# A flamingo block on one core: experts' half steps, the first batch's residual and norm, and values in column halves

**Profile.** How to read it: one execution, slowest core, us unless ns; L and a number is a source line. 1 busy time by engine, 2 the same in 40 slices (tenths; PEclk the granted TensorE clock), 3 DMA queues, 4 the chain that set the end, 5 groups by cost and what they waited for, 6 DMA issues and landing times.

```text
span 1201.5 us, 17644 instructions
## 1 busy us (share of the span) xinstructions
PE 1043.4 (87%) x6700; PEld 610.0 (51%) x6700; DVE 745.6 (62%) x1556; ACT 541.1 (45%) x1059; POOL 233.0 (19%) x250
## 2 busy tenths in 40 slices
PE   5988888988998898888899889888889888889898
PEld 4445646653443564655343466565434356456433
DVE  6647375387855738448775755736785674763567
ACT  4364454534544355444353447443535334535222
POOL 1314032220003205032000412303100140322200
PEclk9899999999999999999999999999999999999879
DMA  8220000001121000000212000000111200000022
GB/s 240 50 37 1 1 1 1 1 1 56 47 59 30 1 2 1 1 1 3 68 49 44 27 1 1 2 1 0 38 46 55 35 1 1 1 1 1 1 90 62
DMA packets 60868, 31.72 MB, mean 26 GB/s; under 512 B 38189, under 2 KB 51184, under 8 KB 60784
## 3 DMA queue, kind: packets, MB, share of 16 engines
q1 hardware_dynamic: 59684, 30.42, 9.5%
q10 hardware_dynamic: 972, 0.16, 0.1%
q0 software_dynamic: 128, 0.01, 0.0%
HBM read 28.02 MB, written 2.36 MB: 25 GB/s over the span
## 4 chain that ended last, share of the span: by engine, by line
PE 64%; DVE 21%; ACT 11%; issue 4%; DMA 0%; SPq 0%; DVEq 0%; ACTq 0%
PE bank L1194 5%; PE bank L1187 4%; PE bank L1008 4%; PE bank L896 4%; PE bank L1081 4%; PE bank L1200 4%; PE bank L994 3%; PE bank L811 3%; PE bank L968 3%; PE bank L1039 3%; DVE mx L1848 2%; PE bank L1009 2%; PE bank L710 2%; PE bank L660 2%; PE bank L796 2%
## 5 line engine op out<-in xcount | busy, mean ns | idle before, releaser
L593 POOL TENSOR_TENSOR arena<-arena,rot 128x256 f32<-128x256 f32 x64 | 53.2, 832 | 561.3 <-ACT arena L1397 561.3
L1706 DVE TENSOR_REDUCE mx<-bank 128x2 f32<-128x512 f32 x128 | 81.7, 683 | 29.0 <-PE bank L768 28.5
L1349 ACT ACTIVATE PT<-bank 128x512 f32<-128x512 f32 x128 | 69.5, 595 | 65.7 <-PE bank L796 65.6
L896 PE MATMUL bank<-w_qkv,hT 128*128 128x512 f32 x192 | 88.7, 601 | 7.7 <-DVE hT L1734 5.1
L1522 ACT ACTIVATE arena<-bank,vhalf 128x512 f32<-128x512 f32 (+1 forms) x68 | 46.8, 688 | 104.5 <-PE bank L1187 104.5
L710 PE MATMUL bank<-cf 128*128 128x512 f32 x176 | 88.6, 609 | 0.0
L2041 DVE SCALAR_TENSOR_TENSOR arena<-bank,vcol,wb 128x512 f32<-128x512 f32 x64 | 48.0, 749 | 65.4 <-ACT arena L1522 54.3
L1454 ACT ACTIVATE PT<-bank 128x320 f32<-128x320 f32 x128 | 48.8, 433 | 64.9 <-PE bank L994 64.9
L1194 PE MATMUL bank<-nT,w_u 128*128 128x512 f32 x128 | 73.4, 657 | 1.9 <-DVE arena L2055 1.9
L1848 DVE TENSOR_REDUCE mx<-bank 128x2 f32<-128x384 f32 (+1 forms) x96 | 53.2, 597 | 33.7 <-PE bank L968 33.7
L1861 DVE RECIPROCAL rsum<-bank 128x4 f32<-128x4 f32 x64 | 11.5, 180 | 99.3 <-PE bank L1022 98.5
(11 more groups left out here) (238 smaller groups left out, 2194.9 us busy)
## 6 DMA issues: line engine op xcount, KB each, us to landing
wb<-w_dram SPq DMA_DIRECT2D x128, 128.0 KB, 2.9
w_qkv<-in_L_ffn_wqkv SPq DMA_DIRECT2D x2, 768.0 KB
x_tok<-in_x SPq DMA_DIRECT2D x4, 256.0 KB, 3.0
c_tok<-in_ctx SPq DMA_DIRECT2D x4, 256.0 KB, 3.3
order_dram<-att SPq DMA_DIRECT2D x16, 64.0 KB, 4.1
x_tok<-order_dram SPq DMA_DIRECT2D x8, 128.0 KB, 2.1
out<-o_out SPq DMA_DIRECT2D x4, 256.0 KB, 2.3
w<-in_L_ffn_w SPq DMA_DIRECT2D x2, 341.0 KB
```

Source lines behind the costliest of these rows:

```text
L593: nc.gpsimd.tensor_tensor(qk_s[:, m, :, 0:h2], qk[:, m, :, h2:LD], tab[:, :, 0:h2].to_broadcast([128, LH, h2]), ALU.mult)
L896: mm(bank[proj[n % 6]][:, :], hT[:, :, :].rearrange("p b n -> p (b n)")[:, 128 * t:128 * t + 128], w_qkv[:, l, INNER * part:INNER * part + ...
L1349: A(PT[:, n % 4, :, :].rearrange("p a b -> p (a b)"), bank[5 + n % 2][:, :], ACT.Exp, scale=float(DH) ** -0.5).then_inc(s_a_exp, 1)
L1706: V.tensor_reduce(mx[:, t, 8 * e + 2 * pp:8 * e + 2 * pp + 2], bank[3 + e][:, :].rearrange("p (a k) -> p a k", a=2), AX_X, ALU.max).then_i ...
```

**Old kernel.**

| | before |
|---|---|
| median of 3 runs | 1203.59 us (1202.55 to 1213.24) |
| the profiled execution | 1203.48 us |
| its span | 1201.5 us |
| mean granted TensorE clock | 0.979 |
| busy: PE (matmul) / PEld (weight load) | 1043.4 us (87%) / 610.0 us (51%) |
| busy: DVE (VectorE) / ACT (ScalarE) / POOL (GpSimd) | 745.6 us (62%) / 541.1 us (45%) / 233.0 us (19%) |
| chain that ended last | PE 64%, DVE 21%, ACT 11%, issue 4% |

**Reference program.**

```
# first attention (q from the layer-normed x, k and v from the context)
attn = softmax(einsum('bhqd,bhkd->bhqk', qh, kh) / sqrt(8))
att  = einsum('bhqk,bhkd->bhqd', attn, vh)
return att.reshape(b, s, d)        # heads and tokens reordered: x = x + tanh(g) * this
...
# local attention, per layer
h = shift_token(x)
q, k, v = split(h @ wqkv, 3)       # 8 heads of 64
q, k = rotary_xpos(l2norm(q) * qs, l2norm(k) * ksc)
sim  = where(mask, -max, einsum('bhwid,bhwjd->bhwij', q * 8.0, k))
o    = einsum('bhwij,bhwjd->bhwid', softmax(sim), v)
x    = x + o @ wo
x    = x + (a * gelu(g)) @ w2 + b2 # a, g = split(layernorm(shift_token(x)) @ w1 + b1)
...
# experts, per token, over the layer-normed x: E = 32 of I = 64, weights from the top 8,
# and a shared expert: sum_e w_e * (silu(n @ Wg_e) * (n @ Wu_e)) @ Wd_e
```

**Patch.** Three things are changed together. The loop of the first attention takes 9 + s + s // 4 half steps by round s instead of 9 + s, so that six remain behind it. The residual and norm of the first sequence are put among those six; the final residual of the turn before moves behind that norm on VectorE, and its transposes and copies behind the first tile's projections on TensorE and ScalarE; the store of the first sequence's heads goes ahead of the last expert weights on the DMA queue. In the local attention the ones column goes away: two heads' values fill the two column halves of the array (64 output partitions each), and for each four heads a product with 32 columns of ones gives the sums, in the second half of the odd group's bank; copies, transposes and quotients follow that layout, and the exponentials have eight buffers instead of four.

```diff
--- before.py
+++ after.py
@@ -116,6 +116,10 @@
             PER_TURN[s.num] = per_turn
             return s
 
+        def reached(s):
+
+            return 9 + s + s // 4
+
         def until(step):
 
             done = [0]
@@ -210,7 +214,7 @@
         qk_ss = sb("qk_ss", [128, 2 * T, LH])
         qk_lg = sb("qk_lg", [128, 2 * T, LH])
         qk_in = sb("qk_in", [128, 2 * T, LH])
-        lv = sb("lv", [128, T, LH, LD + 1])
+        lv = sb("lv", [128, T, LH, LD])
         top = sb("top", [128, T, TOPK])
         tsum, tinv = sb("tsum", [128, T]), sb("tinv", [128, T])
         wb = sb("wb", [128, WB, TOK])
@@ -249,6 +253,11 @@
         o_tok = part(8192, 2048).rearrange("p (t h d) -> p t h d", t=T, h=LH)
         oT = part(10240, 2048).rearrange("p (c n) -> p c n", c=4)
         gel, hid = (part(4608 + 1536 * n, 1536).rearrange("p (c n) -> p c n", c=len(HCH)) for n in range(2))
+        def probs(n):
+
+            n = n % 8
+            return PT[:, n, :, :].rearrange("p a b -> p (a b)")[:, 0:320] if n < 4 else part(320 * (n - 4), 320)
+
         lkT = part(0, 2048, arena2).rearrange("p (c n) -> p c n", c=4)
 
         OUTER = H * DH * DH
@@ -369,7 +378,7 @@
         s_l_values = sem("s_l_values", 16)
         s_l_values_out = sem("s_l_values_out", 16)
         s_l_values_turned = sem("s_l_values_turned", 16)
-        s_l_reciprocal = sem("s_l_reciprocal", 16)
+        s_l_reciprocal = sem("s_l_reciprocal", 8)
         s_l_normalised = sem("s_l_normalised", 16)
         s_l_heads_turned = sem("s_l_heads_turned", 8)
         s_l_heads_out = sem("s_l_heads_out", 8)
@@ -509,10 +518,10 @@
                     if i > 0:
                         for n in ((4, 5, 6), (7, 8), (9, 10), (11, 12))[t]:
                             turns[i - 1]["weights_spread"](n)
+                turns[i]["order_heads"](0)
                 if i > 0:
                     for n in (13, 14, 15):
                         turns[i - 1]["weights_spread"](n)
-                turns[i]["order_heads"](0)
                 turns[i]["order_heads"](1)
                 if i > 0:
                     turns[i - 1]["store"]()
@@ -862,7 +871,7 @@
                     for s in range(PAIRS_A + 1):
                         if s < PAIRS_A:
                             score_A(s)
-                        experts(9 + s)
+                        experts(reached(s))
                         if s < PAIRS_A - 8:
                             scores_A(8 + s)
                         if s == 2 and not before:
@@ -876,14 +885,14 @@
                         if s == 10:
                             back_A(0)
                     back_A(1)
+                    experts(30)
+                    result_A(0)
+                    experts(31)
+                    centre_pe(xT, 0, 3, s_stream, NB + 1)
+                    experts(32)
+                    var_pe(1, 0, 3)
                     experts(STEPS)
-                    result_A(0)
-                    kept_awake(1, 6)
-                    centre_pe(xT, 0, 3, s_stream, NB + 1)
-                    var_pe(1, 0, 3)
-                    if before:
-                        before["final_turned"]()
-                    kept_awake(1, 6)
+                    kept_awake(2, 6)
 
                 def project(l, t):
                     pe.wait_ge(s_shifted, of(s_shifted, 2 * NB * l + t // TPB + 1))
@@ -929,6 +938,7 @@
                     for l in range(LAYERS):
                         for t in range(0 if l == 0 else 1, T - 1):
                             if l == 0 and t == 1 and before:
+                                before["final_turned"]()
                                 before["final_copied"]()
                             if l == 0 and t == TPB:
 
@@ -1001,13 +1011,20 @@
                             pe.wait_ge(s_l_exp, of(s_l_exp, l * NB * LH + 2 * g + 2))
                             if g >= 2:
                                 pe.wait_ge(s_l_values_out, of(s_l_values_out, l * NB * LH // 2 + g - 1))
-                            for e in range(2):
-                                o, h = bank[g % 2][0:LD + 1, N * e:N * e + N], 2 * p + e
-                                P = PT[:, (2 * g + e) % 4, :, :].rearrange("p a b -> p (a b)")
-
-                                mm(o[:, 0:192], lv[:, TPB * bb, h, :], P[:, 0:192], start=True, stop=True)
-                                last = mm(o[:, 128:256], lv[:, TPB * bb + 1, h, :], P[:, 192:320],
-                                          start=False, stop=True, skip_group_check=True)
+                            o = bank[g % 2]
+                            for kt in range(2):
+                                w, q0 = 192 - 64 * kt, 128 * kt
+                                for e in range(2):
+                                    last = mm(o[64 * e:64 * e + 64, q0:q0 + w], lv[:, TPB * bb + kt, 2 * p + e, :],
+                                              probs(2 * g + e)[:, 192 * kt:192 * kt + w], start=kt == 0, stop=True,
+                                              skip_group_check=True)
+                            if g % 2:
+                                for kt in range(2):
+                                    w, q0 = 192 - 64 * kt, 256 + 128 * kt
+                                    for n in range(4):
+                                        last = mm(o[32 * n:32 * n + 32, q0:q0 + w], ones[:, 0:32],
+                                                  probs(2 * g - 2 + n)[:, 192 * kt:192 * kt + w], start=kt == 0, stop=True,
+                                                  skip_group_check=True)
                             last.then_inc(s_l_values, 1)
 
                         def back_B(g):
@@ -1016,12 +1033,8 @@
                             pe.wait_ge(s_l_values_out, of(s_l_values_out, base + g + 1))
                             if g >= 2:
                                 pe.wait_ge(s_l_normalised, of(s_l_normalised, base + g - 1))
-                            for t in range(TPB):
-                                for e in range(2):
-                                    k = 2 * t + e
-                                    last = tr(bank[2 + g % 2][:, (LD + 1) * k:(LD + 1) * k + LD + 1],
-                                              oraw[0:LD + 1, g % 2, N * e + 128 * t:N * e + 128 * t + 128],
-                                              ident[0:LD + 1, 0:LD + 1])
+                            for at in range(0, 512 if g % 2 else 256, 128):
+                                last = tr(bank[2 + g % 2][:, at:at + 128], oraw[:, g % 2, at:at + 128], ident)
                             last.then_inc(s_l_values_turned, 1)
 
                         def o_turned(t):
@@ -1349,7 +1362,7 @@
                         A(PT[:, n % 4, :, :].rearrange("p a b -> p (a b)"), bank[5 + n % 2][:, :], ACT.Exp,
                           scale=float(DH) ** -0.5).then_inc(s_a_exp, 1)
                         if n % 2:
-                            experts(9 + n // 2)
+                            experts(reached(n // 2))
                         if n in (9, 17, 25):
                             t = n // 8 - 1
                             act.wait_ge(s_a_values, of(s_a_values, 4 * t + 4))
@@ -1362,17 +1375,16 @@
                         if n == 3:
                             act.wait_ge(s_c_k_min, of(s_c_k_min, 1))
                             A(kf_exp[:, :], kf_min[:, :], ACT.Exp).then_inc(s_c_k_exp, 1)
-                    experts(9 + PAIRS_A)
+                    experts(reached(PAIRS_A))
                     act.wait_ge(s_a_values, of(s_a_values, PAIRS_A))
                     A(osum[:, T - 1, :], bank[7][:, 0:256], ACT.Copy).then_inc(s_a_sums_out, 1)
+                    experts(31)
+                    squared(1, 0, 3)
                     experts(STEPS)
                     log_exp()
-                    squared(1, 0, 3)
                     norm_act(1, 0, 3)
-                    if before:
-                        before["final_stored"]()
-
-                def local():
+
+                def local(before):
 
                     for l in range(LAYERS):
                         def inverse(t):
@@ -1390,7 +1402,7 @@
                                 act.wait_ge(s_l_projected, of(s_l_projected, n + 1))
                                 src = bank[proj[(3 * t + part) % 6]]
                                 if part == 2:
-                                    A(lv[:, t, :, 0:LD], src[:, :].rearrange("p (h d) -> p h d", h=LH), ACT.Copy)\
+                                    A(lv[:, t, :, :], src[:, :].rearrange("p (h d) -> p h d", h=LH), ACT.Copy)\
                                         .then_inc(s_l_projection_out, 1)
                                     continue
                                 m = 2 * t + part
@@ -1419,7 +1431,8 @@
                             act.wait_ge(s_l_values, of(s_l_values, base // 2 + g + 1))
                             if g >= 2:
                                 act.wait_ge(s_l_values_turned, of(s_l_values_turned, base // 2 + g - 1))
```

(52 more changed lines are left out.)

**Effect.** Change in run time: -1.4%.

| | before | after |
|---|---|---|
| median (6 runs each) | 1204.59 us | 1189.87 us |
| ratio, 95% interval | | 0.9861 (0.9820 to 0.9901) |
| the profiled execution | 1203.48 us | 1187.45 us |
| its span | 1201.5 us | 1185.6 us |
| mean granted TensorE clock | 0.979 | 0.983 |

The change is faster by 14.7 us in the medians. The ratio and its interval are estimated from all runs; the ratio of the two medians alone would be 0.9878. Two stretches of the timeline of after answer to those shown of before. The first is the end of the expert steps in the third turn (start, length, engine and line, [idle before <- releaser]).

The account below looks back on a forecast made before the run. The prediction took TensorE to bound the kernel where the change acts. Net 3.5 to 4 us in each of three turns made 11 us, plus 1 us from the local attention: 1191.5 us, range 1183 to 1201.

Parts of the forecast that it names:

- The tail: End of first attention, turns two to four: first projection about 2.6 us after last expert product, not 6.45; 3.8 us less.
- The inserted products: Three small products put among the last half steps, about 1.2 us, fall into TensorE's idle time (9.7 us for 7.7 of matmuls).
- The longer loop: Four half steps moved into the first attention's loop cost TensorE 5.2 us against about 6.0 alone: 0.5 us more gained.
- What is given back: Before the second projection TensorE waits some 2 us for the final copies; about 0.8 us of it reaches the chain.
- The local attention: Value products of two groups fall from 2.28 to 1.38 us, sums add 0.69, transposes 0.2; 1 us off in all.
- The strongest other way: Local attention's column halves don't overlap: each group pays 1.14 us plus sums, ending near 1215 us; slower was given 0.05.

**Why the prediction was right, and where it was not.**

**Main cause.** Of the 14.7 us between the medians, the larger part comes from the end of the first attention in the second to fourth turn: from the loop's first scores to the first local projection the kernel takes 63.24 us instead of 66.86, 10.9 us in three turns, of which 1.5 are given back before the first maxima. The change without its local attention part measured a ratio of 0.9891 (0.9852 to 0.9930). The second cause, 5.4 us, is that in the first sequence's groups of the local attention VectorE no longer stands at a quotient with the last tile's rotation behind it; the local part alone measured 0.9963 (0.9933 to 0.9994), and that order alone, put into the kernel before, shortens the same stretch from 22.67 to 21.77 us, where the change has 22.00.

**The tail (said: 3.8 us off each of three turns).** Right: from the start of the last expert product to the first projection 2.68 us instead of 6.45, so 3.77. The norm came even earlier than said: the table load starts 2.4 us ahead of the last product and not under the fillers (products of 512 columns whose result nobody uses). Even with all ten half steps left behind the loop the tail is 2.68 us, so the longer loop has no part in it. With the final residual, transposes and copies put back ahead of the projections it is 3.24 us: 0.56 us of the gain come from deferring them, the other 3.2 from placing residual, centring and variance among the half steps. The new order of the DMA queue is probably needed for this, though no run took it away alone: the changed kernel's result transposes start 2.2 us behind the transposes that end the loop, while the kernel before issued the read of their input only 7 us behind them.

**The inserted products (said: free, since TensorE idles two of 9.7 us there).** This step failed. With ten half steps still behind the loop, the stretch from the first scores to the projection falls by only 2.50 us while the tail falls by 3.77: 1.27 us are paid for about 1.2 us of matmuls. The idle time was there, but in another place. Of the two microseconds, 1.6 lie behind the last gate product, in the 4.15 us that its chain takes (ScalarE's activation, three operations of VectorE, the last product). The three products stand ahead of that gate product, where five matmuls of 4.3 us filled 4.63 us and only 0.3 us were idle. With them this part takes 5.88 us, 1.25 more, and the chain behind it still takes 4.16. TensorE's wait ahead of the last product grows from 0.82 to 1.42 us, but its idle time ahead of the two products before it, 0.6 us, is gone. Whether the same products would be free behind the last gate product was not tried.

**The longer loop (said: 0.5 us a turn).** Right way, wrong size: with 9 + s steps restored the stretch is 1.12 us longer. The loop grows by 5.15 us, just the matmuls of four half steps, with no new stall (the forecast had set something aside for waits for VectorE); alone they had cost 6.27. With the free insertion and this term together, 4.3 us were forecast for this stretch and 3.62 measured.

**What is given back (said: 0.8 us before the first maxima).** Right where the clock held: 22.87 us instead of 22.07 and 22.10. TensorE waits 1.37 us for the final copies ahead of the second projection, where some 2 us were said. With the final work put back ahead of the projections that stretch is 22.01 us in one turn and, at a mean granted clock of 0.93, 22.93 and 22.94 in the other two, and the tail 0.56 us longer.

**The local attention (said: TensorE gains next to nothing, 1 us in all).** The sizes of the products were nearly right: a group's values take 0.69 to 0.70 us instead of 1.14, and the sums of two groups 0.69. Over the four groups of a sequence TensorE pays 2.8 us for values instead of 4.5, 1.4 us for the sums, and 1.5 us for the transposes instead of 1.0: 0.2 us more than before. By "TensorEngine Tiling (Array Packing)" of the Trainium skill, section Overview, a stationary side of at most 64 columns can run up to twice as fast and one of at most 32 up to four times. Here the halves give 1.6 times for values that had 65 columns, and the quarter-wide sums run four heads in 0.69 us. That more work for TensorE in the groups of the change is paid in full was shown by doing the sums twice: 0.54 us more work a pair of groups gave 1.08 us more time for each sequence. But the term was mis-sized: 5.4 us instead of 1. The forecast added up the lengths of matmuls and copies and had no term for the order of VectorE's queue: it didn't ask what stood behind a quotient there. In the old order VectorE waited 3.05 us at the first reciprocal, the rotation of the last tile behind it was late, ScalarE's inverse norm and exponentials after it, and TensorE lost 0.68 us. "PSUM — Partial Sum Buffer" of the Trainium skill, section Engine vs sequencer instructions, has it that the queues of ScalarE and VectorE are strict FIFO. The trace agrees: the rotation did not start before the quotient ahead of it was done. With the first quotient put behind the rotation in the kernel before, old layout and all, the three waits are gone and a pass is 0.90 us shorter. Since the whole local part gives 0.67, halves, sums, copies, pairing and the eight buffers together cost about 0.2 us in each pass, which is about what TensorE's matmuls there grow by.

**The strongest other way (said: halves that don't overlap, near 1215 us)** did not happen: 0.70 us for two heads.

**The sum.** Forecast 12 us, measured 14.7 in the medians: 11 against 9.4 us for the attention's end after what is given back, and 1 against 5.4 for the local part. The two errors partly offset each other, so that the forecast time came within 2 us of the measured one is partly luck. A higher clock is not the main cause: the means are 0.979 and 0.983, and with all stretches from the first attention's loop to the last maxima taken at the full clock the change still gains 13.8 us. But single runs of the changed kernel go from 1182.11 us at a mean clock of 0.990 to 1196.16 at 0.977, so a difference of a few microseconds between medians of six can be the clock's.

**What to carry to other kernels.**

When work in an in-order queue waits for another engine, look at what stands behind it: an operation that nobody needs yet and that waits 3 us for its input is cheap to issue later and expensive to issue early. Idle time belongs to a place and not to a stretch: find the instructions between which the engine stands, since work put ahead of the product that starts the last chain delays the whole chain by its full length, though the idle time behind it would have held it. And before a new layout is credited with a gain, put its change of order alone into the old kernel.

**What the runs showed of the hardware that was not expected.**

The stretch from the first projection to the first maxima, the same instructions in every turn, took either about 22.05 us or 22.9 to 23.0 where the final copies come ahead of the projections: in the turns 2 to 4 of four such kernels (the one before, the one with the local part alone, the one with the final work put back, the one with the late quotient) it was the longer one 6 times in 12, at a mean granted clock of 0.93 where the shorter ones had 1.00. The four 512-column fillers in it show the same: before, in the second turn, and after, in the third.

```profile
378.41 5.29 PE L710 MATMUL bank<-cf 128*128 128x512 f32 x8
```

```profile
664.05 3.60 PE L719 MATMUL bank<-cf 128*128 128x512 f32 x8
```

In the four kernels that defer the final work it took 22.87 to 22.90 us in all 12 such turns, and never at the lower clock. Just before those fillers TensorE idled 1.77 to 1.79 us ahead of the second sequence's centring in the kernel before and the three like it, and 0.57 to 0.59 us in the four that defer, which have their 1.37 us of idle earlier. The first turn, which has no final work to defer, goes with this: there the idle is 1.86 or 1.87 us in all eight kernels, and the stretch took 22.15 to 22.18 us at 1.00 in four of them and 22.76 to 23.09 at 0.93 in the other four, one of which (the one with the sums done twice) defers. So the lower clock came in 10 of 20 turns with the long idle and in none of 12 with the short one. That the shorter idle is what keeps the clock up is likely but not shown: no run changed it alone.
